# GpSimd's low-part subtraction of the expert weights, placed ahead of the softmax normalisation

### Which function is being tuned?

```python
# attention on the low frequencies, a causal convolution on the high ones
Xh = rfft(chunks, axis=2)                       # chunks of 64, 8 sequences of 1024 x 128
p = softmax(scores); o = p @ v                  # X_low.real and X_low.imag
y = conv(X_high, dw); y = gelu(y); y = y @ pw   # 7 taps, real and imaginary part
x = layernorm(x + irfft(concat(alpha * A + (1 - alpha) * X_low, H * g + X_high)))
# eight experts, the two farthest centroids of each token
for e in range(8):
    h = silu(x @ Wg[e] + bg[e]) * (x @ W1[e] + b1[e])
    out = out + we[:, e:e + 1] * (h @ W2[e] + b2[e])
x = layernorm(x + out)
```

### What was edited?

In each step the low-part subtraction moves ahead of the two normalisations and no longer waits for `conv_done`; its wait for `whi_done` stays.

```diff
                     if T:
                         squares(t - 1)
+                    pool.wait_ge(s["whi_done"], t + 1)
+                    e = bass.ds(t, 1)
+                    v.tensor_tensor(wts[:, e, 2 * HF:4 * HF].rearrange("p a h -> p (a h)"), st[:, 0:2 * HF],
+                                    wts[:, e, 0:2 * HF].rearrange("p a h -> p (a h)").bitcast(F32), ALU.subtract).then_inc(s["wlo_done"], 1)
                     for i in range(2):
                         pool.wait_ge(s["rec_done"], 2 * t + i + 1)
                         if Y:
                             pool.wait_ge(s["pt_done"], 2 * t)
                         v.tensor_tensor(Pb[:, i, :, :], Sb[:, i, :, :], rs[:, i, :].unsqueeze(2).broadcast_to((P, NHP, LT)), ALU.mult).then_inc(s["pn_done"], 1)
-
-                    pool.wait_ge(s["conv_done"], 2 * t + 2)
-                    pool.wait_ge(s["whi_done"], t + 1)
-                    e = bass.ds(t, 1)
-                    v.tensor_tensor(wts[:, e, 2 * HF:4 * HF].rearrange("p a h -> p (a h)"), st[:, 0:2 * HF],
-                                    wts[:, e, 0:2 * HF].rearrange("p a h -> p (a h)").bitcast(F32), ALU.subtract).then_inc(s["wlo_done"], 1)
```

### Where does the old version spend its time?

How to read it: one execution, slowest core, us unless ns; L and a number is a source line. 1 busy time by engine, 2 the same in 40 slices (tenths; PEclk the granted TensorE clock), 3 DMA queues, 4 the chain that set the end, 5 groups by cost and what they waited for, 6 DMA issues and landing times.

```text
span 593.3 us, 13804 instructions
## 1 busy us (share of the span) xinstructions
PE 506.1 (85%) x4090; PEld 476.9 (80%) x4090; DVE 388.7 (66%) x1121; ACT 341.2 (58%) x721; POOL 287.4 (48%) x414
## 2 busy tenths in 40 slices
PE   3878999999999511269999999999999999999990
PEld 3766888898886500259999999999999999999990
DVE  2569888989988888952343446455555646666663
ACT  3466879878886301134555555656566665755561
POOL 0133463564455001534444444676777777654543
PEclk9779999999999655587999999999999999999995
DMA  8231435526430200300000000111111111100000
GB/s 233 68 99 34 113 102 136 134 61 162 122 93 27 71 0 2 25 19 20 16 20 22 16 20 20 28 34 38 34 33 38 39 33 34 37 25 19 19 24 31
DMA packets 48975, 31.16 MB, mean 53 GB/s; under 512 B 14251, under 2 KB 46582, under 8 KB 48918
## 3 DMA queue, kind: packets, MB, share of 16 engines
q1 hardware_dynamic: 43974, 20.87, 13.9%
q0 software_dynamic: 4224, 8.75, 5.4%
q10 hardware_dynamic: 720, 0.82, 0.5%
HBM read 21.73 MB, written 8.69 MB: 51 GB/s over the span
## 4 chain that ended last, share of the span: by engine, by line
PE 52%; issue 3%; DVE 3%; POOL 2%; DMA 1%; ACT 0%; POOLq 0%; DVEq 0%
PE ps L1449 25%; PE ps L1467 17%; PE ps L1457 9%; PE ps L1480 1%; DMA bias_parts<-blo 1%; POOL wo L1284 0%; DMA xs<-rows_dram,idx 0%; POOL we L1286 0%; POOL out_dram L1416 0%; POOL blo L1291 0%; POOL xs L1304 0%; DVE xs L1633 0%; ACT xs L1509 0%; POOL bhi L1289 0%; DVE Lc L1073 0%
## 5 line engine op out<-in xcount | busy, mean ns | idle before, releaser
L1449 PE MATMUL ps<-wts,xh 128*128 x620 | 155.3, 334 | 1.2 <-issue 1.2
L1622 DVE TENSOR_TENSOR h<-ps,sg 128x684 f32<-128x684 f32 x78 | 67.6, 867 | 90.2 <-PE ps L1449 87.7
L1467 PE MATMUL ps<-w2s,hT 115*128 (+1 forms) x930 | 116.5, 274 | 0.3 <-DVE xs L1633 0.3
L1427 POOL TENSOR_TENSOR xl<-xT,xh 127x128 fp32r<-127x128 f32 x155 | 68.0, 459 | 99.3 <-ACT xh L1524 94.8
L1467 PEld LDWEIGHTS ps<-w2s,hT 115*128 115x128 f32 (+1 forms) x930 | 109.9, 191 | 0.6 <-issue 0.6
L1449 PEld LDWEIGHTS ps<-wts,xh 128*128 128x128 f32 x620 | 105.5, 192 | 1.4 <-issue 1.3
L1449 PE MATMUL ps<-wts,xl 128*128 x310 | 100.0, 323 | 0.0
L1535 ACT ACTIVATE sg<-ps 128x684 f32<-128x684 f32 x78 | 57.7, 739 | 68.0 <-PE ps L1449 67.6
L1544 ACT ACTIVATE hT<-ps 114x768 f32<-114x768 f32 x78 | 63.0, 808 | 56.1 <-PE ps L1457 56.1
L1633 DVE SCALAR_TENSOR_TENSOR xs<-ps,xs 128x128 f32 x155 | 54.4, 351 | 52.7 <-PE ps L1467 35.6
L1416 POOL DMA_INDIRECT out_dram<-xs,idx x64 | 62.9, 982 | 25.8 <-issue 17.6
(11 more groups left out here) (280 smaller groups left out, 858.9 us busy)
## 6 DMA issues: line engine op xcount, KB each, us to landing
xt<-_attn_hidden_states_dram SPq DMA_DIRECT2D x8, 512.0 KB, 6.1
xres<-_attn_hidden_states_dram SPq DMA_DIRECT2D x7, 512.0 KB, 5.3
rows_dram<-x1s SPq DMA_DIRECT2D x7, 512.0 KB, 3.7
w2s<-in_L_ffn_W_dram SPq DMA_DIRECT2D x8, 171.0 KB
st<-in_L_ffn_Wg_dram SPq DMA_DIRECT2D x8, 171.0 KB, 2.3
st<-in_L_ffn_W_dram SPq DMA_DIRECT2D x8, 171.0 KB, 2.4
stl<-in_L_ffn_Wg_dram SPq DMA_DIRECT2D x8, 171.0 KB, 3.2
stl<-in_L_ffn_W_dram SPq DMA_DIRECT2D x8, 171.0 KB, 3.6
```

What stands on the lines that cost most here:

```text
L1427: v.tensor_tensor(xl[0:D - 1, i % 2, u, :], xT[0:D - 1, bass.ds(off[u], P)], xh[0:D - 1, i % 2, u, :].bitcast(F32), ALU.subtract).then_inc ...
L1449: mm = pe.matmul(ps[:, 2 * w + u, 0:HF], a[:, t % 2, u, :], wflat[:, bass.ds(w1[u] + (b + w * HF), HF)], start=(k == 0), stop=(k == 2))
L1467: mm = pe.matmul(ps[:, low(t) + u, 0:D], hT[0:n, t % 2, u, k, :], w2flat[0:n, bass.ds(w1[2 + u] + k * D, D)], start=(k == 0), stop=(k == 2))
L1622: v.tensor_tensor(h[:, t % 2, 0:units(t), :], ps[:, 2:2 + units(t), 0:HF], sg[:, 0:units(t), :], ALU.mult).then_inc(s["h_done"], 1)
```

### What were the times without the change?

| | before |
|---|---|
| median of 3 runs | 596.11 us |
| profiled execution, its own time | 595.41 us |
| its span | 593.3 us, 13804 instructions |
| PE busy | 506.1 us (85%) |
| DVE busy | 388.7 us (66%) |
| ACT busy | 341.2 us (58%) |
| POOL busy | 287.4 us (48%) |
| POOL L963 (Pb), x16 | 19.2 us, mean 1199 ns; idle before 54.7 us, on DVE rs L830 |
| DVE L742, YR taps, x48 | 32.3 us, mean 673 ns |
| DVE L742, YI taps, x48 | 30.2 us, mean 630 ns |

### What was predicted before the run?

VectorE and TensorE were taken to work almost without a gap in a steady 20.8 us step, GpSimd having slack. 6 x 0.85 = 5.1, plus about 0.75 and 0.1, gave about +5.9: 601.9 us, range 598.5 to 603.6.

### Faster or slower?

Slower: a run takes 0.68% more time than it did.

The changed kernel takes 600.68 us (median of 6 runs, 600.13 to 602.06), the kernel before 595.87 us beside it (6 runs, 593.56 to 597.58). The ratio is 1.0068, with a 95% interval from 1.0041 to 1.0096: 4.1 us slower, between 2.4 and 5.7; the two medians lie 4.8 us apart. All 23 executions on record of the changed kernel lie between 597.04 and 603.02 us, with a median of 600.14. The profiled execution of the changed kernel took 602.22 us, its span is 600.2 us.

What follows compares the result with a forecast made beforehand.

Steps and rivals of the forecast that it cites:

- The old place was nearly free: GpSimd behind the normalisation: subtraction overlaps eight bn_stats (1.64 us), then GpSimd waits 2.02 us for vh; nothing behind starts sooner.
- The size of one collision: VectorE's 416-wide tap at the new place waits for GpSimd's subtraction, ending near 135.5 instead of 134.67, 0.85 us late.
- Step 0: First step of phase 1: the moved subtraction costs about 0.75 us.
- Step 1: Second step: about 0.1 us lost; copy earlier against taps, TensorE sets first score block and hides most of 1.4 us gain.
- step 2: First of the six steps 2 to 7, each forecast to lose 0.85 us, together 5.1.
- The strongest way to be wrong: Tap and subtraction run side by side, step 1's old collision due to transfers: 596.0 us; chance within 0.3% 0.11, faster 0.04.

### Why was the prediction right?

**The cause.** The kernel is slower because GpSimd's 1.64 us low-part subtraction now runs under a tap of the imaginary convolution on VectorE, and the tap can't finish until GpSimd is done: it takes 1.67 us in place of 0.64, in every loop step. Two kernels show it, and in the loop steps TensorE's granted clock was 1.00 before and after. With the subtraction left at its new place and only the tap moved behind the second score block, the time is 595.73 us against 595.57 for the kernel before and 600.68 for the changed one. With the collision left and the loads of the next weights, which the change makes start earlier, held back until both convolutions are done, it stays at 599.71 us. Those loads are then still 2 us earlier than before the change, but the kernel with the moved tap has them as early as the changed one and loses nothing.

**The old place was nearly free: right.** The forecast was that nothing behind it would start sooner, since GpSimd already waited 2.02 us for VectorE's vh. After the change it waits 5.24 us for the same vh.

**The size of one collision: right in sum, by luck in its parts.** The forecast had the tap end 0.4 us behind GpSimd's end and 0.85 us late, with nothing behind it on VectorE to take up the delay. It ends 0.46 us behind it and 1.02 us late, because the subtraction starts 0.2 us after ScalarE's copy, not 0.06. And 0.17 us of it is taken up: in the kernel before, VectorE's second sum had to wait for ScalarE's second exponential (L639), and in the changed kernel the exponential is done by then. The first three lines are the kernel before, the others the changed one:

```profile
137.28 0.65 ACT L639 ACTIVATE Sb<-Sb 128x512 f32<-128x512 f32 x1
137.29 0.60 DVE L742 SCALAR_TENSOR_TENSOR YI<-XF,dw,YI 128x384 f32<-128x384 f32 x1
137.96 0.69 DVE L828 TENSOR_REDUCE sm<-Sb 128x8 f32<-128x512 f32 x1
...
142.45 0.65 ACT L639 ACTIVATE Sb<-Sb 128x512 f32<-128x512 f32 x1
143.49 0.59 DVE L742 SCALAR_TENSOR_TENSOR YI<-XF,dw,YI 128x384 f32<-128x384 f32 x1
144.00 0.68 DVE L828 TENSOR_REDUCE sm<-Sb 128x8 f32<-128x512 f32 x1
```

From the 384-wide tap to that sum it was 0.67 us before and is 0.51 after. What is left is 0.85 us, and the loop step is longer by that: 21.63 against 20.78 us. That the later start and the delay taken up cancel is luck; the wait of the tap for GpSimd's end is not.

**Step 0: right. Step 1: right in size, not in its reason.** The forecast was 0.75 and 0.1 us. In step 0 the way from the first maximum to the second reciprocal grew from 5.79 to 6.58 us, by 0.79. In step 1 the 1.4 us collision of the real convolution's taps went away (six taps 4.04 us in place of 5.45), and the first score block came no sooner for it: from XL to the first maximum 9.51 us before and 9.56 after. The forecast gave as reason that TensorE sets that time. TensorE took back a part (VectorE waits 0.60 us for it behind the taps, where 0.21 us passed before), but the moved subtraction took back more. It fell on the opening multiplication of the imaginary convolution. The first line is the kernel before, the others the changed one:

```profile
47.34 0.44 DVE L739 TENSOR_SCALAR YI<-XF,dw 128x448 f32<-128x448 f32 x1
...
47.68 1.64 POOL L961 TENSOR_TENSOR wts<-st,wts 128x684 fp32r<-128x684 f32 x1 [8.92 <-ACT wts L636]
47.94 1.63 DVE L739 TENSOR_SCALAR YI<-XF,dw 128x448 f32<-128x448 f32 x1
```

This multiplication reads one tensor from SBUF, not two, and it was held as well: 1.63 us in place of 0.44, ending 0.25 us behind GpSimd's end (49.57 and 49.32). The first maximum then followed without waiting for TensorE, for which it had waited 0.22 us before.

**The total: inside the range, 1 to 2 us less than forecast.** The forecast was 5.9 us. The ratio of the two kernels gives 4.1 (2.4 to 5.7), the six executions of each have medians 4.8 us apart, and the median of all 23 executions of the changed kernel lies 4.6 us above the 595.57 us of 26 executions of the kernel before that were run beside the experiments. With the loads held back the ratio gives 5.1 (3.0 to 7.3). Half a microsecond of the difference is in step 2, which the forecast counted with a full 0.85 us. There VectorE's addition to `xres`, behind the second reciprocal, waits for its load in both kernels, before the change (first line) and after it (second line):

```profile
76.54 1.28 DVE L841 SCALAR_TENSOR_TENSOR xres<-xres,ps 128x512 f32<-128x512 f32 x2 [0.82 <-DMA xres<-_attn_hidden_states_dram]
78.40 1.28 DVE L841 SCALAR_TENSOR_TENSOR xres<-xres,ps 128x512 f32<-128x512 f32 x2 [0.55 <-DMA xres<-_attn_hidden_states_dram]
```

From the first maximum of the step to this addition it was 7.07 us and is 7.47, only 0.40 more. In steps 3 to 7 the same stretch grew by 0.85 to 0.87 us each (6.20 to 7.05 in four of them). With 0.79 in step 0 and nothing in step 1 the profiled pair has 5.4 us of collisions, where the forecast summed to 5.9. What gives back the rest is open: single executions of the kernel before lie between 592.8 and 598.0 us, and the stretches of lower TensorE clock in phase 1 fall differently in each profile (below).

**The strongest way to be wrong did not come about.** It was that the old collision in step 1 had come from transfers, and that tap and subtraction run side by side. In the kernel with the loads held back the step 1 collision is back with them (six taps take 5.29 us, GpSimd's subtraction starting at 42.92 within them), and in the loop steps of the changed kernel the tap is held before the loads into `st` begin (it ends at 140.87, and they are issued from 143.44 on). The loads of `xres` and `xt` do run beside it, but they also run beside the tap of the kernel before (issued at 133.51 and 134.49), where it takes 0.64 us.

**A wait for data is not the only reason for a wait.** The one on the convolutions guarded no tensor that the subtraction reads or writes. Taken away alone, with the subtraction's position in GpSimd's program unchanged, it costs 2.2 us (597.64 us, ratio 1.0037): the subtraction then meets the last two taps, which take 2.45 us together in place of 1.22, and 0.74 us of that is taken from a gap ahead of the copy XL.

**What the Trainium skill says of it.** "SBUF — State Buffer", section "Who interferes with whom", says that VectorE instructions with two SBUF inputs contend with GpSimd instructions that read SBUF, that one with at most one SBUF input outside the 2-port modes doesn't, and that whoever comes first holds the shared interface for the whole instruction. The traces agree: the tap (two SBUF tensors) took 1.67 us in place of 0.64; maxima and differences out of PSUM kept their 0.69 us; eight bn_stats kept their 1.64 us. The opening multiplication, with one SBUF tensor, was held too (1.63 us in place of 0.44). By that rule it would have to be in a 2-port mode, and the traces don't show the mode of an instruction.

The same page, section "A bandwidth-pool intuition that's wrong (but worth ruling out)", says that such a stall is no proportional slowdown. A kernel with half of the subtraction at the new place and the other half at the old one agrees: the tap ended 0.45 us behind GpSimd's end after 0.48 us side by side, and 0.46 us behind it in the changed kernel after 1.21 us. It was 0.29 us late, where the rate of the changed kernel (1.02 us late after 1.21 us) would give 0.40.

### What carries over to other kernels?

An idle stretch of GpSimd is only free if VectorE at that time runs operations that GpSimd doesn't hold; look for what VectorE runs there before work is moved into it. Held here were the taps, which read two tensors from SBUF, and a multiplication of one SBUF tensor by a weight; not held were the operations that read the scores from PSUM and the bn_stats. The held operation shows in the profile as a longer duration (here the mean of the YI taps, 772 ns after 630), not as a wait. A lost collision is priced from GpSimd's end, not from the overlap: the held tap ends some 0.45 us behind it, so a shorter GpSimd instruction can make it nearly vanish (0.11 us a step with half of it). That one started a little earlier would do the same follows from this, but no run tried it. Where both must stay, moving the operation on VectorE can do as well as moving the one on GpSimd: here the swap of a tap with a score block made the new place free.

### What was not expected of the hardware?

In step 3 TensorE's granted clock fell in the changed kernel. The stretches of the span around it, with their length, TensorE's busy time and instructions, the granted clock, the share of the DMA engines and GB/s:

```profile
77.00:79.00 2.00, 1.62 (x15) 1.00 1.06 263
79.00:81.00 2.00, 1.18 (x6) 0.69 0.91 221
81.00:83.00 2.00, 2.00 (x11) 0.50 0.15 55
83.00:85.00 2.00, 2.00 (x19) 0.95 0.00 0
```

It is the lower level, 1.2 of 2.4 GHz, for some 3 us from about 79.8 on, after TensorE had stood idle for 1.20 us ahead of the transposes of `Pb`. The step took 23.77 us from one first `Pb` to the next, 2.12 more than before. The stretch with the low clock, from VectorE's addition to `xres` to its copy XL, grew by 1.61 us of that (4.96 to 6.57). In the kernel before the same stretch was granted in full:

```profile
77.00:79.00 2.00, 1.20 (x12) 1.00 0.11 30
79.00:81.00 2.00, 2.00 (x20) 1.00 0.00 0
```

The three kernels with the whole subtraction at the new place show the fall, in the one profile of each; the four others don't. It isn't the loads (the kernel that holds them back has it too, with the clock at 0.52 from 79 to 81), and not the idle time alone: with only the wait for the convolutions removed TensorE was idle for 1.19 us at the same point and kept its clock. It is not what makes the changed kernel slower, since the kernel with the tap moved behind the second score block, with the subtraction at the new place, has it too (0.55 and 0.60 from 77 to 81, the same stretch 6.58 us) and a median of 595.73 us. In the one profile of that kernel the first maximum of step 0 came at 26.34, where it came at 28.47 with the same tap order and the subtraction at the old place, which offsets the 1.6 us; how often the fall comes outside the profiled executions isn't known. In step 1 the clock went the other way and made the changed kernel's XL come 0.41 us sooner after `Pb`. Why it falls in step 3 is open.
